# A mixture-of-experts and linear-attention layer: attention before the experts, token rows placed in regions per expert, expert outputs added into the output by DMA

## The edit

The token pass forms keys and gate logits, and the queries as well, which are stored in DRAM; it sums products of keys and normalized rows (256 columns and a one), and the value weights are applied once per sequence to these sums (`kv`). The gate of a sequence is worked out one sequence later: `rank` counts, for each tile, the places of its tokens in 16 regions, one for each expert and choice (the choice with the lower expert number, and the one with the higher), and `send_rows` writes each token's normalized row with its number and shares into both regions. The attention stage follows, with numerators and denominators from unsplit float32 products of half the width, and stores input plus attention into the output. Then 140 expert blocks run in two passes of 70, one for each choice: `load` reads 128 consecutive rows, ScalarE scales the result by the share when it copies it, and `scatter` adds it into the output. The weights are split by ScalarE and GpSimd. The loop of a block's matmuls, turn and hop is kept but for the buffers and the place of a turn.

The core of the diff:

```diff
-    NB = PAIRS // P + E
+    NB = CHOICES * PASS_BLOCKS
...
-    pair_dram = nc.dram_tensor("expert_out_by_pair", (PAIRS + NB * P, C), F32, kind="Internal").ap()
+    rows_dram = nc.dram_tensor("rows_by_expert", (ROWS, W), F32, kind="Internal").ap()
+    q_dram = nc.dram_tensor("queries", (GROUPS, P, HALVES, GT), F32, kind="Internal").ap()
...
+        def attention_done(eng):
+            eng.wait_ge(based, 2 * GROUPS)
+            for s in base_out:
+                eng.wait_ge(s, 16 * GROUPS // 2)
+            eng.wait_ge(out_ready, 2 * GROUPS)
+
+        def experts_may_start(eng):
+            pool_done_with_rows(eng)
+            attention_done(eng)
+            eng.wait_ge(table_ready, 2 * CHOICES)
...
+            def send_rows(s, tiles):
+
+                k = s % 2
+                for u in tiles:
+                    for c in range(CHOICES):
+                        pool.indirect_dma_start(rows_dram, bass.IndirectOffsetOnAxis(ap=slot_u[:, k, u, c:c + 1], axis=0),
+                                                ring[:, NT * k + u], None).then_inc(rows_out[k][u // TILES], 16)
...
-                pool.indirect_dma_start(xg[:, slot], None, token_dram, bass.IndirectOffsetOnAxis(ap=gather_index[:, slot], axis=0)
-                                        ).then_inc(gathered[slot], 16)
...
+            def load(p, k):
+
+                b, slot = STEP * p + k, k % RING
+                wait(pool, scattered[slot], 16 * (STEP // RING) * p)
+                at = pool.value_load(row_of[0:1, bass.ds(b, 1)], min_val=0, max_val=ROWS - P)
+                pool.dma_start(xg[:, slot], rows_dram[bass.ds(at, P), :]).then_inc(gathered[slot], 16)
+
+            def scatter(b, k):
+
+                slot = k % RING
+                pool.wait_ge(y_copied, b + 1)
+                pool.sem_inc(pool_passed, 1)
+                pool.indirect_dma_start(out_flat, bass.IndirectOffsetOnAxis(ap=xg[:, slot, TOKEN:TOKEN + 1].bitcast(U32), axis=0),
+                                        ys[:, k % OUTS], None, bounds_check=B * T - 1, oob_is_err=False,
+                                        compute_op=ALU.add).then_inc(scattered[slot], 16)
...
-                        nc.tensor.matmul(ps_z[:, t % 2, 0, 0:C + E], xns[:, slot, s_, h, cols], wkgs[:, m_, h, :],
-                                         start=first, stop=last)
-                        ins = nc.tensor.matmul(ps_z[:, t % 2, 1, 0:C], xns[:, slot, s_, h, cols], wvs[:, m_, h, :],
-                                               start=first, stop=last)
...
+            def sums(i):
+
+                s, u = i // NT, i % NT
+                pe.wait_ge(k_ready, i + 1)
+                if u == 0:
+                    wait(pe, h_copied, HALVES * s)
+                for h in range(HALVES):
+                    ins = nc.tensor.matmul(ps_kv[:, h, 0:C + 1], kt[:, i % KTS, h * P:(h + 1) * P], ring[:, ring_slot(i), 0:C + 1],
+                                           start=u == 0, stop=u == NT - 1)
+                ins.then_inc(kv_used, 1)
+
+            def queries(n, m):
+                wait(pe, q_done, HALVES * n + m)
+                cols = slice(m * P, (m + 1) * P)
+                for h in range(HALVES):
+                    product(ps_q[:, :], lambda p: (wqhi, wqlo)[p][:, h, cols], lambda p: xns[:, n % 2, p, h, :], h == 0, False)
...
+            for n in range(GROUPS + 1):
+                if n >= 1:
+                    turn_attention(n - 1)
+                if n < GROUPS:
+                    numerator_denominator(n, 0)
...
+                if n >= 1:
+                    output_projection(n - 1, 0)
+                if n < GROUPS:
+                    numerator_denominator(n, 1)
+                if n >= 1:
+                    output_projection(n - 1, 1)
...
-                    nc.tensor.matmul(ps_table[:, 0:NB], row_hot[:, k, c, t], col_vals[:, k, c, t],
-                                     start=is_zero(n) and t == 0, stop=last and t == TILES - 1).then_inc(hot_used, 1)
```

More of the change, by code:

```diff
@@ L38 @@
 CHOICES = 2
-RING = 8
-STEP = 8
+TOP = 8
+HI, LO = 0, 1
+PASS_BLOCKS = 70
+STEP = 10
+RING = 10
+AHEAD = 4
+HOPS = 5
+OUTS = 5
+QUADS = 4
 LAYER_LAG = 4
 TURN_LAG = 3
-HOPS = 4
-OUTS = 4
-QUADS = 4
 LAG = 3
-TOP = 8
-HI, LO = 0, 1
+KTS = 4
+ONE, TOKEN, SHARES, W = 256, 257, 258, 260
+NOWHERE = 1 << 20
 PASSES = ((HI, HI), (HI, LO), (LO, HI))
@@ L153, in block_kernel @@
[L153 to L164, removed]
@@ new lines, in every_tile, with ring_slot, ring_wait @@
+        def every_tile():
+            for s in range(B):
+                for u in range(NT):
+                    yield s, u // TILES, u % TILES, GB * s + u // TILES, NT * s + u
+        def ring_slot(i):
+            return i % (2 * NT)
+        def ring_wait(eng, n):
+            s, j = n // GB, n % GB
+            if s >= 2:
+                eng.wait_ge(rows_out[s % 2][j], 16 * TILES * CHOICES * (s // 2))
+        GATE_AT = {0: (0, 1), 1: (2,), 2: (3,), 3: (4, 5), 4: (6,), 5: (7, 8), 6: (9, 10), 8: (11, 12, 13)}
@@ L408, in _ @@
-            store_rows(0)
-            load_x(2, 0)
-            store_split(0, 0)
-            def sequence(s, last):
-                for j in range(GB):
-                    n = GB * s + j
-                    if last and j == GB - 1:
-                        continue
-                    store_rows(n + 1)
-                    if not (last and j > 0):
-                        load_x(n + 3, (j + 1) % 2)
-                    store_split(n + 1, (j + 1) % 2)
-                    if j == 1 and not is_zero(s):
-                        store_kv(s - 1)
@@ new lines, in store_q @@
+            def store_q(n, m):
+                sp.wait_ge(q_done, HALVES * n + m + 1)
+                sp.dma_start(q_dram[n][:, m], qo[:, m]).then_inc(q_stored[m], 16)
+            load_x(0)
+            load_x(1)
+            sp.dma_start(wkg_raw[:, :, 0:C], rows(wk)).then_inc(wkg_in, 16)
+            with nc.allow_non_contiguous_dma(reason="32 byte rows of the gate"):
+                sp.dma_start(wkg_raw[:, :, C:C + E], rows(wg)).then_inc(wkg_in, 16)
+            sp.dma_start(wvs[:, :, :], rows(wv)).then_inc(wv_in, 16)
@@ new lines, in store_base @@
+            def store_base(n):
+                sp.wait_ge(based, 2 * (n + 1))
+                sp.dma_start(out_rows[n], xt[:, n % 2]).then_inc(base_out[n % 2], 16)
+            sp.wait_ge(bias_ready, 16)
+            load_q(0)
+            load_q(1)
+            load_x_again(0)
+            load_x_again(1)
+            for n in range(GROUPS):
+                if n + 2 < GROUPS:
+                    load_q(n + 2)
+                store_base(n)
+                if n + 2 < GROUPS:
+                    load_x_again(n + 2)
@@ L486, in _ @@
-            load_terms(1, 1)
-            def pair(p, more):
-                for k in range(2):
-                    n = 2 * p + k
-                    if k < more and not is_zero(n):
-                        load_xnb(n + 3, (k + 1) % 2)
-                    if not is_zero(p):
-                        load_terms(n, k)
-                        store_out(n - 2, k)
-            pair(0, 2)
-            pair(1, 2)
-            with sp.Fori(2, GROUPS // 2 - 2) as p:
-                pair(p, 2)
-            pair(GROUPS // 2 - 2, 1)
@@ new lines, in number_tokens, with split_w1 @@
+            def number_tokens(s):
+                for j in range(GB):
+                    ring_wait(pool, GB * s + j)
+                k = NT * (s % 2)
+                pool.iota(ring[:, k:k + NT, TOKEN].bitcast(I32).rearrange("p (g t) -> p g t", t=TILES),
+                          pattern=[[GT, GB], [1, TILES]], base=s * NT * P, channel_multiplier=TILES).then_inc(tokens_ready, 1)
+            def split_w1(e, h):
+                pool.wait_ge(w1_hi, HALVES * e + h + 1)
+                pool.tensor_tensor(w1lo[:, e, h], w1_raw[:, e, h], w1hi[:, e, h].bitcast(F32),
+                                   ALU.subtract).then_inc(w1_split, 1)
@@ L633, in step @@
+            experts_may_start(pool)
+            for k in range(AHEAD):
+                load(0, k)
+            for e in range(5, E):
+                split_w2(e)
+            def step(p, last, choices):
                 for k in range(STEP):
-                    ahead = k + RING
+                    ahead = k + AHEAD
                     if not (last and ahead >= STEP):
-                        gather(p + ahead // STEP, ahead % STEP)
+                        load(p + ahead // STEP, ahead % STEP)
+                    if isinstance(p, int) and p == MID and k == LAYER_LAG:
+                        for s in scattered:
+                            pool.wait_ge(s, 16 * PASS_BLOCKS // RING)
@@ new lines, in leading_w2, with copy_sums @@
+            def leading_w2(e):
+                act.wait_ge(w_in[e % 2], 16 * ((E + e) // 2 + 1))
+                for h in range(HALVES):
+                    part = slice(h * FC // 2, (h + 1) * FC // 2)
+                    nc.scalar.copy(w2hi[:, e, part], w2_raw[:, e, part]).then_inc(w2_hi, 1)
```

(144 more changed lines are left out.)

1495 lines of the change are left out of this document (646 added, 849 removed).

## The computation

```python
xn = _layernorm(x, axis=-1)
# attention of xn
q = jax.nn.elu((x @ Wq.T + bq).reshape(Bx, Tx, H, D)) + 1.0
k = jax.nn.elu((x @ Wk.T + bk).reshape(Bx, Tx, H, D)) + 1.0
v = (x @ Wv.T + bv).reshape(Bx, Tx, H, D)
kv = jnp.einsum('bthd,bthe->bhde', k, v)
denom = jnp.einsum('bthd,bhd->bth', q, k.sum(axis=1))
num = jnp.einsum('bthd,bhde->bthe', q, kv)
out = (num / jnp.clip(denom, 1e-06, None)[..., None]).reshape(Bx, Tx, Cx) @ Wo.T + bo
# experts of xn
probs = jax.nn.softmax(xt @ Wg, axis=-1)
topw, topi = jax.lax.top_k(probs, 2)
topw = topw / jnp.sum(topw, axis=-1, keepdims=True)
combine = jnp.sum(jax.nn.one_hot(topi, E) * topw[..., None], axis=1)
h = jax.nn.relu(jnp.einsum('nd,edf->enf', xt, W1))
y = jnp.einsum('ne,end->nd', combine, jnp.einsum('enf,efd->end', h, W2))
# result: x + attention(xn) + experts(xn)
```

## Where the time went without the edit

| | us |
|---|---|
| time, median of 3 runs (lowest to highest) | 951.31 (950.46 to 952.68) |
| time of the profiled execution | 947.91 |
| its span in the trace | 946.0 |
| TensorE busy in the span | 807.5 (85%) |
| VectorE busy | 723.6 (76%) |
| GpSimd busy | 552.0 (58%) |
| ScalarE busy | 500.2 (53%) |

### One profiled run, no edit

How to read it: one execution, slowest core, us unless ns; L and a number is a source line. 1 busy time by engine, 2 the same in 40 slices (tenths; PEclk the granted TensorE clock), 3 DMA queues, 4 the chain that set the end, 5 groups by cost and what they waited for, 6 DMA issues and landing times.

```text
span 946.0 us, 21863 instructions
## 1 busy us (share of the span) xinstructions
PE 807.5 (85%) x5227; PEld 698.1 (74%) x5228; DVE 723.6 (76%) x1756; ACT 500.2 (53%) x998; POOL 552.0 (58%) x507
## 2 busy tenths in 40 slices
PE   3988888746649999999999999999999869999995
PEld 3888877635537787777787777787778748989884
DVE  4899899899947777777777777777777617888896
ACT  3665655436614554454555454554445547676762
POOL 2545545345546666666665566666565226887884
PEclk9999999959979999999999999999999989999998
DMA  6777676400038777877877778877777777988864
GB/s 228 262 268 267 251 248 240 150 24 1 1 107 221 226 213 223 227 220 224 227 219 216 227 219 223 228 217 216 225 217 218 202 298 284 329 313 327 315 233 145
DMA packets 189238, 205.67 MB, mean 217 GB/s; under 512 B 18320, under 2 KB 163088, under 8 KB 183056
## 3 DMA queue, kind: packets, MB, share of 16 engines
q1 hardware_dynamic: 169488, 161.15, 53.8%
q0 software_dynamic: 13056, 35.67, 12.1%
q10 hardware_dynamic: 6656, 8.39, 3.1%
HBM read 115.88 MB, written 89.26 MB: 217 GB/s over the span
## 4 chain that ended last, share of the span: by engine, by line
PE 73%; DVE 15%; issue 6%; DMA 3%; ACT 1%; SPq 1%; DVEq 1%; POOL 0%; POOLq 0%; ACTq 0%
PE ps_h L1271 22%; PE ps_y L1271 21%; PE ps_n L1271 5%; PE ps_out L1271 4%; PE ps_x L1366 4%; PE ps_q L1271 3%; PE ps_z L1292 3%; PE ps_table L1354 3%; PE ps_z L1294 3%; DVE col_vals L1105 3%; DVE kt L917 2%; DVE xns L903 2%; PE ps_kv L1306 2%; PE ps_o L1434 1%; PE ps_t L1281 1%
## 5 line engine op out<-in xcount | busy, mean ns | idle before, releaser
L619 POOL DMA_INDIRECT xg<-xn_by_token,gather_index x136 | 168.8, 1241 | 123.5 <-DVE gather_index L1144 74.5
L1271 PE MATMUL ps_y<-w2s,hts 128*128 x1632 | 230.2, 290 | 4.3 <-DVE hts L1167 4.3
L1271 PE MATMUL ps_h<-w1s,xgs 128*128 x816 | 220.8, 406 | 10.8 <-DVE xgs L1153 6.2
L1271 PEld LDWEIGHTS ps_y<-w2s,hts 128*128 128x128 f32 x1632 | 203.8, 188 | 11.9 <-issue 6.9
L1161 DVE STREAM_TRANSPOSE hq<-ps_h 128x512 f32<-128x512 f32 x136 | 151.8, 1116 | 69.7 <-PE ps_h L1271 69.2
L1167 DVE SCALAR_TENSOR_TENSOR hts<-ht,hts 128x512 fp32r<-128x512 f32 x136 | 146.7, 1078 | 64.7 <-ACT hts L791 64.7
L626 POOL DMA_INDIRECT expert_out_by_pair<-ys,pair_index x136 | 134.3, 987 | 79.4 <-issue 53.6
L1271 PEld LDWEIGHTS ps_h<-w1s,xgs 128*128 128x128 f32 x816 | 145.0, 189 | 47.0 <-issue 18.2
L781 ACT CAST xgs<-ps_x 128x256 fp32r<-128x256 f32 x136 | 50.7, 373 | 238.6 <-PE ps_x L1366 236.2
L791 ACT ACTIVATE hts<-ht 128x512 fp32r<-128x512 f32 x136 | 156.5, 1151 | 6.5 <-DMA ht<-hidden_blocks 6.3
L1292 PE MATMUL ps_z<-wkgs,xns 128*128 128x264 f32 x384 | 102.9, 304 | 8.2 <-DVE xns L903 8.2
(11 more groups left out here) (150 smaller groups left out, 1333.8 us busy)
## 6 DMA issues: line engine op xcount, KB each, us to landing
hidden_blocks<-hq SPq DMA_DIRECT2D x544, 64.0 KB
ht<-hidden_blocks SPq DMA_DIRECT2D x136, 256.0 KB
xn_split<-xns SPq DMA_DIRECT2D x16, 1024.0 KB, 3.8
xnb<-xn_split SPq DMA_DIRECT2D x16, 1024.0 KB, 6.6
yb<-expert_out_by_pair SPq DMA_DIRECT2D x16, 1024.0 KB, 5.3
xt<-in_L_attn_x SPq DMA_DIRECT2D x16, 512.0 KB, 4.8
xn_by_token<-xn SPq DMA_DIRECT2D x16, 512.0 KB, 3.5
wraw<-in_L_ffn_W ACTq DMA_DIRECT2D x32, 256.0 KB, 3.2
```

Source lines behind the costliest of these rows:

```text
L619: pool.indirect_dma_start(xg[:, slot], None, token_dram, bass.IndirectOffsetOnAxis(ap=gather_index[:, slot], axis=0)).then_inc(gathered[sl ...
L1271: ins = nc.tensor.matmul(out, stationary(s_), moving(m_), start=first and i == 0, stop=last and i == len(PASSES) - 1)
```

## A guess before measuring

TensorE was taken to bound the expert stage, with VectorE nearly as close to its limit in the token pass. Routing, token pass, attention and experts summed to 951 - 98 + 45 - 24 + 26 = 900, put at 898 us, range 858 to 944.

## Timing with the edit

Run time went up by 3.8%.

The kernel after takes 989.00 us (median of 4 runs, 982.19 to 991.38), the kernel before 951.99 us (950.46 to 952.82) beside it: a ratio of 1.0379, 95% interval 1.0324 to 1.0434. It is slower by 3.8%. The profiled execution took 982.19 us, its span is 980.6 us.

A forecast was written before the change was run, and what follows sets the result against it.

The forecast's parts named there:

- 230 us for about 185: Token pass: with queries and wider key-value sums moved in, it takes 230 us for about 185, +45 us.
- Some 200 us at nine tenths, and 13 of start: Token pass: TensorE's work comes to some 200 us; nine tenths busy and 13 us of start give 230 us.
- the rival: Expert stage: adds cost four times a plain write, 4.0 us a block, DMA-bound, about 970 us; chance of slower 0.10.
- the experts keep their pace: Expert stage: TensorE bounds it at 3.53 us a block, and this pace was kept for the changed kernel.
- -98 us: Routing stage, about 190 to 288 us: removed, with ranks and slots found in token pass and attention stage, -98 us.
- the four blocks: Expert stage: four more blocks than before, +14 us.
- The forecast for the attention stage: Attention stage: a chain served one group at a time, about 9.3 us for each of 16, 150 us for 174, -24.
- filling and draining: Expert stage: about 12 us more, from waiting until the base output is stored and draining through the last add.

## Looking back

### Why the prediction was wrong

The forecast was 898 us (858 to 944) for a kernel that takes 989.0 us, 3.8% slower than the 952.0 before. By stages the sum was 86 us off: 60 in the token pass, 15 in the routing stage, 5 each in the expert and attention stages. Two costs stand out that the sum put at nothing. The wait for a ring of buffers in the token pass is all of the 37 us between the two kernels: with it taken away the kernel takes 950 to 952 us. The add into the output is 30 us: with it made a plain write, which leaves out the sums, the kernel takes 958.7 us. With both away, and more slots for the rows of blocks, it takes 920.4 us.

**The token pass, "230 us for about 185".** This is the step that failed most. It took 287 us. The sum counted TensorE's work, 13 to 14 us a group, and that is the pace of the first 100 us (408 matmuls in 80 us, TensorE busy 78.45). It did not ask when the buffer that a group writes into comes free. Normalized rows lie in a ring of two sequences, and a row may be overwritten only when GpSimd has sent it to its two regions. GpSimd worked out a later group's inverse deviation, split a weight, and only then sent eight transfers; the statistics for the deviation waited on ScalarE, which waited for the sends. That loop takes 19 to 20 us a group once the ring is full, and ScalarE stands 46.7 us waiting for the sends between 100 and 300 us. With a ring of three sequences the pass ended at 246 us and the kernel took 952.1 us; with nothing but the sends moved ahead of the other two pieces on GpSimd it ended at 254 us and took 950.3 us. That is the main cause: 37 to 39 us of the measured time.

**TensorE's work in that pass.** "Some 200 us at nine tenths, and 13 of start" makes 235 us, not the 230 that was put down. The nine tenths held, the 200 did not: with a ring of three sequences TensorE was busy 225.9 of 245.8 us, 0.92. In that run the key, gate and query products with their biases took 156 us (85.9 and 70.5), where 120 stood in the sum, and the sums over 257 columns 72.6, where 60 stood; turning took 17.6 for 18. So without the wait the pass still ended 16 us later than forecast.

**The adds, named only as the rival.** The prediction kept 3.53 us a block and said that the kernel ends slower if an add costs four times a plain write, which would take the DMA engines' work from 2.8 to 4.0 us a block. It ended slower, but not by that road. With the adds that work was about 3.4 us a block (0.93 of 3.64 us), with plain writes 2.8 (0.81 of 3.45). Nor did an add cost four times a write elsewhere: 1595 ns for 1029 on GpSimd, 5.0 us for 3.2 to land, 144 packets where an indirect transfer before made 48 (13056 over 272). Yet with a plain write the kernel took 30 us less. So the step "the experts keep their pace" came near its number (3.64 us a block) by luck: the changed loop would have been faster than before by 0.1 us a block (3.45 for 3.54), and the add took that and 0.1 us more. About 10 of the 30 us are loads that wait for a row slot whose scatter has not landed: with the sends first, 14 slots and loads six blocks ahead took the kernel from 950.3 to 939.95 us. The other 20 stay (920.4 us with the plain write there). They are hardly GpSimd's instructions, since the loads issued by ScalarE gave 940.8 us while GpSimd waited 205.2 of 400 us for results. The Trainium skill, "DMA: Bandwidth & Descriptors", in "Issuing engines are not separate DMA queues", says that all transfers end on the same 16 engines whichever engine issues them, and that issuing elsewhere saves only sequencer time; that run agrees, with the DMA engines 0.95 busy for 0.94. Part of the 20 us is felt where the second layer waits for the hidden block that comes back through DRAM: TensorE stands 19.8 us there from 500 to 850 us with the add and 11.1 with the write. Whether the packets of the adds on the DMA engines make the hop late, or something else does, is open: with the second layer one more block behind, which was to hide the hop, the kernel took 990.5 us, since VectorE then waited for the hop's stores.

**The routing stage, "-98 us".** It was gone as forecast, but it was 83 us long: read from the slices, its end was put where blocks run at full pace, and not at the first gather at 265 us. That is 15 us.

**The attention stage and the four blocks.** The forecast for the attention stage was sound: one group at a time, 9.3 us for each, 150 us. It took 160 us, and from the first group's turns at 295.6 us to the last's at 434.4 a group takes 9.25 us: 8.5 in the last ones, more in earlier ones, some of which wait for the queries' loads. The 10 us more lie before the first turns and behind the last. The expert stage grew by 31 us against 26, but by two errors that nearly cancel: a block took 3.64 us and not 3.53, which over 140 is 15 us, and filling and draining grew by about 3 us and not 12.

### What to carry to other kernels

When a pass gets a new consumer that empties a buffer, find out when the buffer comes free before adding up the busy times: follow the loop from the write through the consumer's whole instruction order back to the next write, and compare its length with the pace of the busiest engine. An in-order engine that does three things a round should first do the one that others wait for; here that order alone was worth 39 us. An add into DRAM by DMA saves a combining pass, but price it as a slower scatter (here 140 of them cost 30 us over plain writes), and give the buffers it reads from as many slots as its longer landing needs.

### What was not expected of the hardware

The same 140 scatters of 128 rows of 1 KB took 1595 ns of GpSimd as adds and 1029 ns as writes, and landed after 5.0 and 3.2 us. An add made 96 more packets than a write and moved no more counted bytes: the software queue shows 54.62 MB in both, 33792 packets for 20352, and 26.3% of the engines' time for 18.3%, which makes about 0.6 us of all 16 engines more for each add (258 less 176 us, over 140; an estimate). The Trainium skill, "DMA: Bandwidth & Descriptors", in "Rules for kernel authors", says that an accumulating DMA reads its destination and writes it later; the later landing agrees with that, and the byte count of the queue does not show the reading.
